# Expert weights in 8 MB transfers, and the last expert's output in column blocks

## What was changed

From job 1 on, a layer of a unit (8 chunks) comes as one transfer of 8 MB with 128 rows of 64 KB, into one half of the 16 slots. It is asked for when TensorE has used the whole layer that lay there, and TensorE waits for the whole layer. Job 0 keeps its pairs of chunks, now read as part of the 64 KB rows. Expert 7 is computed last; further jobs, if any, come before it. In its last unit w1 comes in two transfers of 4 MB, the first four chunks of w2 in transfers of 1 MB, and the last four chunks are laid out anew as two blocks of 256 columns, which come in pieces of 1, 1, 1, 0.5 and 0.5 MB (rows of 8 or 4 KB). Each block has its own copy, scatter, output copy and store, the last of these on ScalarE's queue. The last unit has no copy of the scatter matrix and no gather for a job behind it.

```diff
+PIECES = ((0, 0, 2), (0, 2, 4), (1, 0, 2), (1, 2, 3), (1, 3, 4))
+LAST = E - 1
+QUAD = W1C // 2
...
+            def expert_layer(expert, c):
+                r = c % RING
+                sp_.dma_start(slot(ring_slot(r), W1C), layer(expert, c // RING, r)).then_inc(layer_in[r // W1C], 16)
+
+            def last_unit(used, w):
+                for i in range(CT):
+                    sp_.wait_ge(chunk_used, used(W1C + i - RING + 1))
+                    sp_.dma_start(slot(ring_slot(W1C + i)), w2_d[LAST, UNITS - 1, :, CHUNK * i:CHUNK * (i + 1)]).then_inc(
+                        first_in[i], 16)
+                for z, (strip, a, b) in enumerate(PIECES):
+                    sp_.wait_ge(chunk_used, used(W1C + CT + (CT * strip + b - 1) // 2 + 1 - RING))
+                    a, b = (STRIP * 4 * (CT * strip + c) for c in (a, b))
+                    sp_.dma_start(w[:, a:b], w2_end_d[:, a:b]).then_inc(strip_in[z], 16)
...
-            for c in range(0, PER_JOB, 2):
+            for c in range(0, PER_JOB, W1C):
                 before = TURN + c if c < RING else PER_JOB + c - RING
-                sp_.wait_ge(chunk_used, before + 2)
-                expert_pair(1, c, ring_slot(c % RING))
-            with sp_.Fori(2, E) as e:
-                for c in range(0, PER_JOB, 2):
-                    sp_.wait_ge(chunk_used, e * PER_JOB + (c - RING + 2))
-                    expert_pair(e, c, ring_slot(c % RING))
+                sp_.wait_ge(chunk_used, before + W1C)
+                expert_layer(1, c)
+            with sp_.Fori(2, LAST) as e:
+                for c in range(0, PER_JOB, W1C):
+                    sp_.wait_ge(chunk_used, e * PER_JOB + (c - RING + W1C))
+                    expert_layer(e, c)
...
+            for c in range(0, RING, W1C):
+                sp_.wait_ge(chunk_used, over * PER_JOB + (LAST * PER_JOB + c - RING + W1C))
+                expert_layer(LAST, c)
+            for k in range(0, W1C, QUAD):
+                sp_.wait_ge(chunk_used, over * PER_JOB + (LAST * PER_JOB + k + QUAD))
+                sp_.dma_start(slot(ring_slot(k), QUAD), w1_d[LAST, UNITS - 1, :, CHUNK * k:CHUNK * (k + QUAD)]).then_inc(
+                    quad_in[k // QUAD], 16)
+            last_unit(lambda k: over * PER_JOB + (LAST * PER_JOB + RING + k), slot(ring_slot(W1C + CT), CT))
...
+                strip_rows(0)
+                scatter(0)
+                strip_rows(1)
+                strip_scatter(0)
+                strip_rows(2)
+                strip_rows(3)
+                strip_rows(4)
+                pe.wait_ge(strip_out, 1)
+                strip_scatter(1)
...
+                    elif not landed and k == 0:
+                        pe.wait_ge(layer_in[0], n * 16 - 16)
...
+                    elif not landed and i == 0:
+                        pe.wait_ge(layer_in[1], n * 16 - 16)
```

More of the change, by code:

```diff
@@ L44 @@
 OVER = (2 * N) // (SLOTS + 1)
-JOBS = E + OVER + 1
+JOBS = E + OVER
 UNITS = 2
@@ L56 @@
 TURN = PER_JOB - SLOTS_ALL
+STRIP = HALF // 2
+PIECES = ((0, 0, 2), (0, 2, 4), (1, 0, 2), (1, 2, 3), (1, 3, 4))
+LAST = E - 1
+QUAD = W1C // 2
 EPS = 1e-5
@@ L89, in ring_slot, with gnn_moe_kernel @@
     return (TURN + r) % SLOTS_ALL
-def gnn_moe_kernel(nc, x_d, rows_d, cols_d, etw_d, gnn_w_d, colb_d, bo_d, gate_d, w1_d, w2_d, out_d):
+def gnn_moe_kernel(nc, x_d, rows_d, cols_d, etw_d, gnn_w_d, colb_d, bo_d, gate_d, w1_d, w2_d, w2_end_d, out_d):
     with ExitStack() as ctx:
@@ L190, in gnn_moe_kernel @@
         bank = [ctx.enter_context(nc.psum_tensor(f"bank{b}", [P, HALF], F32)) for b in range(8)]
+        ps_z = bank[6]
         ps_h, ps_t, ps_y, ps_o = bank[0], bank[1], bank[2:4], bank[4:6]
@@ L257, in gnn_moe_kernel @@
         scat_done = [sem("scat_done0"), sem("scat_done1")]
-        out_ready = [sem("out_ready0"), sem("out_ready1")]
+        out_ready = sem("out_ready")
+        layer_in = [sem(f"layer_in{i}") for i in range(2)]
+        quad_in = [sem(f"quad_in{i}") for i in range(2)]
+        first_in = [sem(f"first_in{c}") for c in range(CT)]
+        strip_in = [sem(f"strip_in{z}") for z in range(len(PIECES))]
+        strip_done, strip_y, strip_scat = sem("strip_done"), sem("strip_y"), sem("strip_scat")
+        strip_out, last_out = sem("strip_out"), sem("last_out")
         stored = sem("stored")
@@ L278, in _, with layer @@
                     sp_.dma_start(slot(gslot(g), 2), gnn_w_d[g // 2]).then_inc(gnn_in[g], 16)
+            def layer(expert, u, r):
+                return w1_d[expert, u] if r < W1C else w2_d[expert, u]
             def expert_pair(expert, c, s):
                 u, r = c // RING, c % RING
-                src = w1_d[expert, u, r // 2] if r < W1C else w2_d[expert, u, (r - W1C) // 2]
+                src = layer(expert, u, r)[:, CHUNK * (r % W1C):CHUNK * (r % W1C + 2)]
                 sp_.dma_start(slot(s, 2), src).then_inc(ring_in[s // 2], 16)
+            def expert_layer(expert, c):
[10 more added lines that the diff above has]
+                    sp_.dma_start(w[:, a:b], w2_end_d[:, a:b]).then_inc(strip_in[z], 16)
             for c in range(0, PER_JOB, 2):
@@ L302, in _ @@
-            sp_.wait_ge(table_ready, 1)
[L303 to L313, removed]
+                sp_.wait_ge(chunk_used, before + W1C)
[4 more added lines that the diff above has]
+                    expert_layer(e, c)
@@ new lines, in _ @@
+            sp_.wait_ge(table_ready, 1)
+            over = sp_.value_load(table[0:1, 0:1], min_val=0, max_val=OVER)
+            with sp_.If(over > 0):
+                with sp_.Fori(LAST, over + LAST) as job:
+                    e = sp_.value_load(table[0:1, bass.ds(job - (LAST - 1), 1)], min_val=0, max_val=E - 1)
+                    for c in range(0, PER_JOB, W1C):
+                        sp_.wait_ge(chunk_used, job * PER_JOB + (c - RING + W1C))
+                        expert_layer(e, c)
@@ L316, in _ @@
+            sp_.wait_ge(out_ready, 1)
+            sp_.dma_start(out_d[:, 0:HALF], out_s[:, 0:HALF]).then_inc(stored, 16)
+            sp_.wait_ge(strip_out, 1)
+            sp_.dma_start(out_d[:, HALF:HALF + STRIP], out_s[:, HALF:HALF + STRIP]).then_inc(stored, 16)
+            sp_.wait_ge(stored, 48)
         @block.gpsimd
@@ L410, in _ @@
             act.wait_ge(table_ready, 1)
-            jobs = act.value_load(table[0:1, 0:1], min_val=E, max_val=E + OVER)
-            with act.Fori(0, jobs) as job:
-                for u in range(UNITS):
[L414 to L421, removed]
@@ L422, in _, with middle @@
-            act.wait_ge(scat_done[0], jobs * UNITS)
-            nc.scalar.copy(out_s[:, 0:HALF], ps_o[0][0:N, :]).then_inc(out_ready[0], 1)
+            over = act.value_load(table[0:1, 0:1], min_val=0, max_val=OVER)
+            def middle(job, u, end=False):
+                n = job * UNITS + u
+                act.wait_ge(chunk_used, n * RING + W1C)
+                nc.scalar.activation(h_s, ps_h[:, :], ACT.Relu).then_inc(h_ready, 1)
+                if u == UNITS - 1 and not end:
+                    act.wait_ge(gather_done, job + 2)
+                    nc.scalar.copy(xg[:, 0:5, :], gathered(6, 5)).then_inc(xg_ready, 1)
+                act.wait_ge(chunk_used, n * RING + W1C + CT)
+                nc.scalar.copy(y_s[:, 0:HALF], ps_y[0][:, :]).then_inc(y_ready[0], 1)
@@ new lines, in _ @@
+            with act.Fori(0, over + LAST) as job:
+                for u in range(UNITS):
+                    middle(job, u)
+            for u in range(UNITS):
+                middle(over + LAST, u, True)
+            act.wait_ge(scat_done[0], over * UNITS + E * UNITS)
+            nc.scalar.copy(out_s[:, 0:HALF], ps_o[0][0:N, :]).then_inc(out_ready, 1)
+            act.wait_ge(strip_done, 1)
+            nc.scalar.copy(y_s[:, HALF:HALF + STRIP], ps_y[1][:, 0:STRIP]).then_inc(strip_y, 1)
+            act.wait_ge(strip_done, 2)
@@ L426, in _ @@
+            nc.scalar.copy(y_s[:, HALF + STRIP:D], ps_z[:, 0:STRIP]).then_inc(strip_y, 1)
+            act.wait_ge(strip_scat, 2)
+            nc.scalar.copy(out_s[:, HALF + STRIP:D], ps_o[1][0:N, STRIP:HALF]).then_inc(last_out, 1)
+            act.wait_ge(last_out, 1)
+            act.dma_start(out_d[:, HALF + STRIP:D], out_s[:, HALF + STRIP:D]).then_inc(stored, 16)
         @block.vector
@@ L623, in _ @@
             steps_done()
-            step(ts(jp[:, 0:E], rank1, -1.0, None, ALU.add))
+            step(ts(jp[:, 0:LAST], rank1[:, 0:LAST], -1.0, None, ALU.add))
             steps_done()
@@ L657, in _ @@
             step(stt(gates, second, r1[:, 6:7], tmp, ALU.mult, ALU.add))
-            step(nc.vector.memset(jg[:, E + OVER:], 0.0))
             steps_done()
-            step(nc.vector.tensor_copy(jg[:, 0:E], gates))
+            step(nc.vector.tensor_copy(jg[:, 0:LAST], gates[:, 0:LAST]))
             steps_done()
@@ L687, in _ @@
             step(nc.vector.tensor_reduce(ot[:, 0, :], val, AX.X, ALU.add))
-            step(nc.vector.tensor_reduce(jg[:, E:E + OVER], vg, AX.X, ALU.add))
```

(90 more changed lines are left out.)

## The computation

```python
x = x + gnn(layernorm(x), ...)            # 7 weights of 1024 x 1024
x = layernorm(x)                          # input of the experts; the residual is x itself
gate_logits = x @ gate_w.T
top_v, top_i = top_k(gate_logits, 2); gates = softmax(top_v)
combine = sum(one_hot(top_i, 8) * gates[..., None], axis=-2)
for e in range(8):
    h = relu(x @ w1[e].T)                 # w1[e]: 4096 x 1024
    y = h @ w2[e].T                       # w2[e]: 1024 x 4096
    out = out + combine[..., e, None] * y
```

## Where the time went without the edit

| What | Value |
|---|---|
| time, median of 3 runs (lowest, highest) | 716.71 us (716.45, 716.72) |
| profiled execution: its own time, its span | 717.56 us, 715.7 us |
| TensorE matmul busy | 476.9 us (67%) |
| VectorE, ScalarE busy | 95.8 us (13%), 54.7 us (8%) |
| granted TensorE clock, mean | 0.87 |
| HBM read | 298.32 MB, 417 GB/s over the span |
| chain that ended last | DMA 73%, TensorE 24%, VectorE 2%, ScalarE 1% |
| weights of the experts | 128 transfers of 2048 KB, median 36.3 us from issue to landing |

### Profiler output for the unedited kernel

The page is one execution under the profiler, slowest core; times in us unless marked ns, Lnnn a source line. Parts: engine busy times, 40 slices in busy tenths (PEclk is TensorE's granted clock), DMA queues, the critical chain, the costliest instruction groups (busy, mean ns, idle before and its releaser), DMA issues.

```text
span 715.7 us, 8830 instructions
## 1 busy us (share of the span) xinstructions
PE 476.9 (67%) x3872; PEld 157.4 (22%) x3872; DVE 95.8 (13%) x239; ACT 54.7 (8%) x134; POOL 5.9 (1%) x10
## 2 busy tenths in 40 slices
PE   4999886995665766665656564665765565666755
PEld 2556554231112111211112110211121110211121
DVE  8715605200000000000000000000000000000000
ACT  3123331000000000000000000000000000000000
POOL 2000000000000000000000000000000000000000
PEclk9999996998879768898989989988799879987887
DMA  9999999999999999999999999999999999999994
GB/s 343 424 426 424 427 426 384 390 427 428 429 426 429 429 427 428 429 430 428 428 429 429 428 429 429 429 429 428 429 429 428 429 429 429 428 429 429 429 428 191
DMA packets 21531, 299.03 MB, mean 418 GB/s; under 512 B 2771, under 2 KB 2771, under 8 KB 3076
## 3 DMA queue, kind: packets, MB, share of 16 engines
q1 hardware_dynamic: 21072, 298.59, 98.4%
q10 hardware_dynamic: 406, 0.09, 0.1%
q0 software_dynamic: 32, 0.04, 0.0%
HBM read 298.32 MB, written 0.39 MB: 417 GB/s over the span
## 4 chain that ended last, share of the span: by engine, by line
DMA 73%; PE 24%; DVE 2%; ACT 1%; issue 0%; ACTq 0%; DVEq 0%
DMA ring<-in_w 72%; PE bank L749 11%; PE bank L918 7%; PE bank L885 2%; DMA etw<-in_etw 1%; PE bank L909 1%; PE bank L868 1%; PE bank L761 1%; PE bank L857 0%; PE bank L778 0%; PE bank L752 0%; PE bank L826 0%; PE bank L845 0%; PE bank L893 0%; DVE qk L491 0%
## 5 line engine op out<-in xcount | busy, mean ns | idle before, releaser
L885 PE MATMUL bank<-ring,xT 128*32 128x512 f32 x1024 | 160.7, 762 | 107.8 <-DMA ring<-in_w 107.4
L918 PE MATMUL bank<-ring,qk 128*32 128x512 f32 x1024 | 149.7, 713 | 83.1 <-DMA ring<-in_w 76.3
L885 PEld LDWEIGHTS bank<-ring,xT 128*32 128x32 f32 x1024 | 31.4, 125 | 230.4 <-DMA ring<-in_w 170.0
L918 PEld LDWEIGHTS bank<-ring,qk 128*32 128x32 f32 x1024 | 30.1, 120 | 184.2 <-DMA ring<-in_w 130.8
L711 DVE COPY qk<-bank 128x512 f32<-128x512 f32 x16 | 11.1, 692 | 288.7 <-PE bank L897 288.7
L909 PE MATMUL bank<-x_s,sc 128*96 128x512 f32 x64 | 39.3, 699 | 13.0 <-DVE x_s L722 13.0
L749 PE MATMUL bank<-ring,qk 128*32 128x256 f32 x576 | 44.1, 390 | 3.0 <-ACT qk L374 2.4
L752 PE MATMUL bank<-ring,qk 128*32 128x256 f32 x192 | 44.0, 390 | 0.0
L722 DVE COPY x_s<-bank 128x512 f32<-128x512 f32 x16 | 11.1, 692 | 240.9 <-PE bank L918 240.9
L416 ACT ACTIVATE qk<-bank 128x512 f32<-128x512 f32 x16 | 9.6, 597 | 419.3 <-PE bank L885 419.3
L749 PE MATMUL bank<-ring,xT 128*32 128x256 f32 x432 | 34.2, 398 | 0.0
(11 more groups left out here) (178 smaller groups left out, 170.0 us busy)
## 6 DMA issues: line engine op xcount, KB each, us to landing
ring<-in_w SPq DMA_DIRECT2D x128, 2048.0 KB, 36.3
ring<-in_gnn_w SPq DMA_DIRECT2D x12, 2048.0 KB, 29.7
ring<-in_gnn_w SPq DMA_DIRECT2D x4, 1024.0 KB, 10.3
x_s<-in_x SPq DMA_DIRECT2D x1, 384.0 KB, 4.4
out<-x SPq DMA_DIRECT2D x2, 192.0 KB, 2.1
cols_i<-in_cols POOLq DMA_DIRECT2D x1, 37.1 KB, 7.4
gate_w<-in_gate ACTq DMA_DIRECT2D x1, 32.0 KB, 11.5
ring<-in_rows ACTq DMA_DIRECT2D x1, 24.8 KB
```

Of the source, the lines that this page charges most:

```text
L885: last = mm(ps_h[SLOTS * j:SLOTS * (j + 1), :], xg[:, k, :], w[:, HALF * j:HALF * (j + 1)], start=(k == 0), stop=(k == W1C - 1))
L918: last = mm(ps_y[d][SLOTS * j:SLOTS * (j + 1), :], h_T[:, P * c + SLOTS * j:P * c + SLOTS * (j + 1)], w[:, j, :], start=(c == 0), stop=(c ...
```

## Measured

Faster: a run takes 1.3% less time than it did.

The kernel after takes 707.2 us (706.93 to 707.7, 4 runs) against 716.58 us (715.94 to 716.72, 4 runs) for the kernel before: 0.987 of the time, 95% interval 0.9852 to 0.9889. The forecast was 712.5 us with a range from 709.0 to 714.8 us.

The account below looks back on a forecast made before the run. From about 130 us on, the stream of expert weights was taken to bound the kernel. Rate 0, stalls 0 and 4.2 us off the tail gave 716.7 - 4.2 = 712.5 us, range 709.0 to 714.8 us.

Parts of the forecast that it names:

- What bounds the kernel: From about 130 us on, only the rate of the expert weight stream and what follows its last byte can move the time.
- Rate: In the weight stream, rows growing from 16 KB to 64 KB save no cost per row; counted as 0.
- Stalls from coarser reuse: In the weight ring, asking for whole 8 MB layers leaves 2 to 9 us before the queue runs dry; counted as 0.
- Tail: From the last weight landing to the end, smaller last pieces cut 9.05 us to 4.9 us, removing 4.2 us.

## Looking back

### Why the prediction was wrong: it priced a row at nothing

The main cause of the gain is the length of the rows in the stream. 16 MB of weights took 39.15 us with rows of 16 KB and 38.70 us with rows of 64 KB; over some 13.5 such units that is about 6 us of the 9.4. With the rows put back to 16 KB and all else kept, the kernel took 713.3 us instead of 707.2; with rows of 32 KB it took 709.5.

- **What bounds the kernel: right.** The forecast said that from 130 us on only the rate of the weight stream and what follows its last byte can move the time. The gain splits that way: the last weight landed 5.95 us earlier (706.65, then 700.7), and the end followed 3.85 us sooner (9.05, then 5.2 us); together 9.8 us, the difference of the two profiled spans.
- **Rate: this step failed.** The forecast counted 0, since "the 8 KB rows at the start already ran at 430 GB/s". The stretch that it read, from 10 to 20 us, has rows of 8 KB only up to about 15 us and rows of 16 KB behind them. In steps of 2 us (below) the 8 KB rows ran at 413 and 419 GB/s, with small packets of other queues among them; 430 is the mean only because of the 475 of the step in which the larger rows begin, as a window counts a row where it starts. Behind it the 16 KB rows ran at 426 GB/s. The runs showed a fixed cost of about 0.6 ns of stream time for each row, 9.5 ns on each of 16 engines: 38.70, 38.85 and 39.16 us for 16 MB in 256, 512 and 1024 rows. The missed term is the 6 us; with it the forecast's own sum gives about 706.5 us.

```profile
10.00:12.00 2.00, 1.01 (x3) 0.61 (x4) 1.85 (x8) 1.97 (x3) 0.00 (x0) 1.00 1.02 413
12.00:14.00 2.00, 2.00 (x15) 0.61 (x17) 2.00 (x4) 0.85 (x2) 0.00 (x0) 1.00 1.01 419
14.00:16.00 2.00, 2.00 (x24) 0.98 (x20) 2.00 (x2) 0.00 (x0) 1.65 (x1) 1.00 1.12 475
...
20.00:30.00 10.00, 10.00 (x183) 5.46 (x179) 5.94 (x6) 0.86 (x2) 0.00 (x0) 1.00 1.01 426
```

- **It is rows and not transfers.** With 16 KB rows a unit took 39.16 us in transfers of 2 MB and 39.17 us in transfers of 8 MB. In a queue that is never empty the number of transfers cost nothing that can be measured. Nor did the layout in memory: the 39.16 us were measured with the new one and the 39.17 us with the old one, and the kernel before, with the old layout and transfers of 2 MB, took 39.15 us.
- **Stalls from coarser reuse: right.** The forecast gave 2 to 9 us of slack before the queue runs dry and counted 0. With whole layers asked for, but rows of 16 KB, a unit took 39.16 us against 39.15 us with pairs. In the kernel after, a transfer of 8 MB landed 27.7 to 29.9 us after it was asked for (from 200 to 600 us), and one layer passes in 19.4 us; so each request lay 8 to 10 us ahead of its turn, the time to start it included.
- **Tail: mechanism right, size nearly.** The forecast was 4.9 us after the last landing, where the trace after shows 5.2 us, and 4.2 us saved, where the traces show 3.85. The last matmuls ended 1.4 us after the last landing instead of 0.9, and the store took 2.2 us instead of 2.5. In the kernel with rows of 16 KB in transfers of 2 MB, where TensorE had its high clock, the new ending took 4.5 us. In the kernel after, the granted clock was 0.50 (1.2 GHz) from 694 to 699 us, the scatter took 1.95 us instead of 1.1, and TensorE still had three pieces to do when the last had nearly landed.
- **What the tail is worth by itself is less.** With only the old ending put back (the copy of the scatter matrix left out) the kernel took 709.4 us, 2.2 us more. In that run the last pair of chunks took 1.97 us at the high clock, in the kernel before 3.62 us at the low one. Of the 3.85 us between the traces, 1.65 are thus the low clock in the trace of the kernel before, 0.35 the copy of the scatter matrix, and about 2 the blocks and small pieces. That the size of 4.2 us nearly came out is in part luck of that clock. Why the clock was low in the one ending and high in the other was not tried.

The Trainium skill bears on the rate in two places. "DMA: Bandwidth & Descriptors", section "Where 436 GB/s comes from", puts the ceiling of a core's transfers to SBUF at 435.2 GB/s. The trace agrees: carried on to no rows at all, the line through the three sizes gives 38.70 - 256 x 0.0006 = 38.55 us, an estimate of 435.2 GB/s; 433.5 GB/s were measured with rows of 64 KB. The same section has the HBM side bind a transfer from HBM to SBUF at about 358 GB/s; the 433.5 GB/s of this kernel, which runs on one core, are above that, and the measurement decides. The same page, section "Why small descriptors are slow (HBM only)", tells of a fixed cost per packet and makes it matter for very small descriptors. Here rows of 16 KB, one packet each, still cost 1.2% more than rows of 64 KB (39.16 against 38.70 us); that this is the page's cost per packet is not shown.

### What to carry to other kernels

In a kernel bound by its weight stream, count the rows and not the transfers: lay the weights out so that a partition's row is as long as the buffers allow, and expect about 9.5 ns for each row on its DMA engine, as measured with rows of 16 to 64 KB. Measure such a rate between landings many units apart; window averages of GB/s hide 1%. Coarser requests are free only while the slack (here 19.4 us for a layer of 8 MB against the 8.5 to 11 us in which TensorE used one) stays positive, and they want small pieces at the very end.

### What the runs showed of the hardware that was not expected

- A transfer into 32 partitions, with rows of 64 KB, ran at 207 GB/s, where one into 128 partitions ran at 433; the kernel took 1259 us. A row of 64 KB took 5.1 us on its DMA engine there, and 2.42 us in the kernel after (medians). Four such transfers in the queue, each to another 32 partitions, did not make up for it. The Trainium skill, "SBUF — State Buffer", section "Door 1: The DMA port swizzle", says that 32 partitions in a row reach 8 of the 16 ports, an asymptote of about 218 GB/s. The rate in the trace agrees, 5% below it; that the ports are the cause was not tried.
- The mean granted clock fell from 0.87 to 0.81, and TensorE idled longer and in one piece (6 to 13 us before a layer, up to 3 us before a pair in the kernel before). It cost nothing in the stream. At the very end a low clock does cost: the last 16 matmul instructions took 3.62 us at 0.50 in the kernel before, and 1.97 us at 1.00 where the old ending stood behind the new stream.
